# Two attention layers with a mixture of experts: from partly looped stages to straight-line code

**Profiler page.** One profiled execution on the slowest core, in us unless ns is written; L12 is line 12 of the kernel. 1 busy time (PEld: TensorE's weight loads), 2 busy tenths in 40 slices (PEclk: granted clock), 3 DMA queues, 4 the chain that ended last, 5 costly groups with the idle time before them and its releaser, 6 DMA issues. The chain is left out here.

```text
span 865.8 us, 26661 instructions
## 1 busy us (share of the span) xinstructions
PE 675.8 (78%) x8394; PEld 550.5 (64%) x8395; DVE 638.0 (74%) x1918; ACT 548.7 (63%) x1250; POOL 459.8 (53%) x613
## 2 busy tenths in 40 slices
PE   0588787687696305888948999999989898999975
PEld 0577666566575203666737777778767776887863
DVE  5589999999999436433446678888688787888883
ACT  0789886876784102455635577776767676677767
POOL 3334375565665651000026677777757676777550
PEclk9999998998988556899978999999999999999985
DMA  6650010111000011233420000000000000000000
GB/s 177 187 196 22 20 38 29 33 32 30 30 23 16 31 36 53 77 95 99 123 62 26 21 20 26 24 21 24 28 24 19 20 25 23 19 22 27 12 9 15
DMA packets 52220, 39.31 MB, mean 45 GB/s; under 512 B 7192, under 2 KB 48792, under 8 KB 51736
## 3 DMA queue, kind: packets, MB, share of 16 engines
q1 hardware_dynamic: 35216, 24.07, 9.5%
q0 software_dynamic: 4096, 8.40, 3.2%
q10 hardware_dynamic: 12808, 5.65, 2.4%
HBM read 25.38 MB, written 12.71 MB: 44 GB/s over the span
## 5 line engine op out<-in xcount | busy, mean ns | idle before, releaser
L493 POOL TENSOR_TENSOR p_pr<-p_pr,p_rc 128x512 f32<-128x512 f32 x64 | 67.6, 1060 | 66.4 <-DVE p_rc L620 65.5
L441 ACT ACTIVATE p_qm<-ps_q,p_bqm,cst 128x128 f32<-128x128 f32 x256 | 92.7, 467 | 0.8
L1125 PEld LDWEIGHTS p_w<-l_wo,p_oT 128*128 128x128 f32 x512 | 64.6, 204 | 38.7 <-issue 37.1
L1217 POOL DMA_INDIRECT p_gy<-slots_out,p_idx x64 | 67.0, 1047 | 36.2 <-POOL p_idx L1214 26.5
L504 POOL DMA_INDIRECT slots_in<-p_x2k,p_idx x64 | 64.4, 1006 | 38.1 <-POOL p_idx L501 27.3
L1125 PE MATMUL p_w<-l_wo,p_oT 128*128 128x128 f32 x512 | 69.2, 292 | 14.9 <-DVE p_y L1389 14.9
L1248 POOL TENSOR_TENSOR p_vd<-p_vd,l_bv 128x1024 f32<-128x1024 f32 x32 | 75.5, 2358 | 0.0
L320 PE MATMUL ps_s<-p_kb,p_qm 128*128 128x128 f32 x512 | 74.5, 308 | 0.3
L843 PE MATMUL p_psg<-gu,p_xT 128*128 x160 | 59.1, 454 | 17.4 <-issue 13.2
L320 PEld LDWEIGHTS ps_s<-p_kb,p_qm 128*128 128x128 f32 x512 | 71.4, 223 | 1.1 <-issue 0.7
L1118 PE MATMUL p_r<-l_wv,p_cT 128*128 128x512 f32 x128 | 65.9, 627 | 7.5 <-DVE p_kb L1300 7.4
(11 more groups left out here) (207 smaller groups left out, 1908.1 us busy)
## 6 DMA issues: line engine op xcount, KB each, us to landing
p_xe<-slots_in SPq DMA_DIRECT2D x80, 64.0 KB, 1.8
slots_out<-p_ye ACTq DMA_DIRECT2D x80, 64.0 KB, 1.6
p_cT<-in_ctx_twice SPq DMA_DIRECT2D x32, 128.0 KB, 2.1
x_all<-in_x SPq DMA_DIRECT2D x8, 256.0 KB, 6.2
p_cT<-in_ctx_turned SPq DMA_DIRECT2D x32, 64.0 KB, 1.8
out_x<-p_y SPq DMA_DIRECT2D x32, 64.0 KB, 1.5
slots_in<-p_zeros SPq DMA_DIRECT2D x1, 1024.0 KB, 5.1
gu<-in_L_ffn_gate_w SPq DMA_DIRECT2D x1, 1024.0 KB, 6.5
```

Of the source, the lines that this page charges most:

```text
L441: last = act.activation(qm[p][:, :, j, :], ps_q[:, 0, :].rearrange("p (b s) -> p b s", b=2), ACT.Identity, bias=bqm[:, j:j + 1], scale=mas ...
L493: g.tensor_tensor(probs, probs, rc[p][:, 8 * b:8 * b + 8].unsqueeze(2).broadcast_to([P, 8, S]), ALU.mult).then_inc(pr_done, 1)
L1125: last = pe.matmul(ps_w[:, 0:D], oT[p][:, c, :, :], wo[:, c, :], start=(c == 0), stop=(c == HP - 1))
L1217: g.indirect_dma_start(gy[p][k][:, :], None, ybuf, bass.IndirectOffsetOnAxis(ap=idx[p][:, k:k + 1], axis=0)).then_inc(got[p], 16)
```

**Starting point.**

- median of 3 runs: 867.46 us (866.61 to 867.82)
- profiled execution: 867.66 us, span 865.8 us
- granted TensorE clock, mean: 0.909 of full
- TensorE matmul / weight load busy: 675.8 us (78%) / 550.5 us (64%)
- VectorE busy: 638.0 us (74%)
- ScalarE busy: 548.7 us (63%)
- GpSimd busy: 459.8 us (53%)
- chain of work that ended last: PE 22%, issue 9%, DVE 8%, POOL 6%
- instruction queues q8 and q14: 0.75 MB and 0.44 MB

**Computes.**

```python
x = x + _L0_xattn_ref(_layernorm(x), ctx, ctx, ...)   # 16 heads of 8, window wider than S=64
x = x + _L0_ffn_ref(_layernorm(x), router_w, gate_w, up_w, down_w)
x = x + _L1_xattn_ref(_layernorm(x), ctx, ctx, ...)   # 16 heads of 64
x = x + _L1_ffn_ref(_layernorm(x), w1, w2)            # quantized activations and weights, gelu

# _L0_ffn_ref: top 2 of 16 experts, with a capacity of 640
w, idx = lax.top_k(softmax(xf @ router_w), 2)
... # rank of each token in its expert; tokens over capacity are dropped
hidden = silu(xe @ gate_w[e]) * (xe @ up_w[e])
out = (hidden @ down_w[e]) * wbuf
combined = zeros.at[dispatch].add(out)
```

**Modification.**

`turns` no longer makes a loop unless it is asked to, and no call asks: all three stages become straight-line code, with constant addresses and constant semaphore values. The function `expert` is unchanged but for `alone`; in straight-line code it takes its other branch, so each packed word is read by itself, where a tile first needs it. The increments of `passed` (the `alone` calls) go everywhere.

```diff
-def alone(eng, passed):
-    eng.sem_inc(passed, 1)
...
-def turns(eng, total, back, ahead, body, unroll, buffers):
+def turns(eng, total, back, ahead, body, unroll, buffers, looped=False):
     first = back + 4
-    steady = max(0, (total - ahead - first) // unroll)
+    steady = max(0, (total - ahead - first) // unroll) if looped else 0
     for n in range(-ahead, first if steady else total + back):
         body(Tiles(total, None, n, unroll, buffers))
     if steady:
...
                 for i in range(0, U - DOWN if looped else 1, PACK):
                     where = bass.ds(ts.reg * U + start + i, 1) if looped else slice(start, start + 1)
-                    alone(nc.tensor, passed)
                     word = nc.tensor.value_load(table[0:1, 1, where], min_val=0, max_val=E ** PACK - 1)
...
                     ge(pe, sub_done, 2 * t)
-                    alone(pe, passed)
                     for c in range(HP):
...
                     v.wait_ge(st2_done, t + 1)
                     ge(v, x2_done, t - G + 1)
-                    alone(v, passed)
                     v.bn_aggr(mv2[:, p, :], stat2[:, :]).then_inc(mv2_done, 1)
```

More of the change, by code:

```diff
@@ L265, in phase1 @@
         g_step, start_step, rs_step = sem("g_step"), sem("start_step"), sem("rs_step")
-        passed = sem("passed")
         n2, nn = sb("p2_n2", [P, 2, E]), sb("p2_nn", [P, E])
@@ L478, in turn @@
                     ge(g, x2_done, q * G)
-                    alone(g, passed)
                     steps.did("eps2", g.tensor_scalar(rstd2[:, :], mv2[:, :, 1], EPS, None, ALU.add))
```

**Forecast.** Stage 3 was taken as a chain between engines led by TensorE, stage 1 as bounded by VectorE. Gains of 11.8 + 8 + 5 + 3 = 28 us took 867.5 us to about 840 us, between 829 and 851.

**Effect.** Change in run time: -6.0%.

The kernel takes 814.42 us after the change (812.17 to 815.27) against 866.77 us before: a ratio of 0.9395, 95% interval 0.9378 to 0.9412, or 52 us less. The profiled execution of after took 814.3 us, with a span of 812.5 us and a mean granted TensorE clock of 0.914.

A forecast was written before the change was run, and what follows sets the result against it.

The forecast's parts named there:

- Stage 3's loop edges: Stage 3, three edges between four loop passes: the extra 3.94 us read at one vanishes with the loop, about 11.8 us.
- Stage 2: TensorE's idle time at pass edges and loop entry goes, slow clock after edges too, less single word reads: net 8 us.
- Stage 1: VectorE-bound tiles, 8.50 us each looped against 7.94 straight: up to 6.7 us gained, counted as 5 us.
- The unused increments: Short sequencer steps, mostly on engines that wait anyway; those ahead of TensorE's matmuls and VectorE's short chains give 3 us.
- Code fetching: Three times the distinct code stalls engines, say 1 us in each of 44 tiles beyond edge costs: about 870 us; slower 0.04.

**Why the prediction was wrong.**

The direction was right and the forecast gain was about half of what came: a gain of 28 us was forecast, to 840 us, and 52 us were measured, to 814.42 us. The main cause of the gain is the disappearance of the loops: with the loops written out and all else as before, the kernel took 827.21 us, 40 us less than before. The other 13 us come from the unused increments. Three of the four terms failed: the increments (3 us forecast, 13 us measured), stage 2 (8 and 15.8 us) and stage 1 (5 and 12.6 us). Point by point:

**Stage 3's loop edges (11.8 us forecast): right.** The reasoning was that a tile whose turn begins a new pass takes 15.58 us instead of 11.64 us, at three edges. With the loops alone gone, first to last scores of stage 3 fell from 366.39 to 353.88 us, 12.5 us. The three edges took 4.06, 3.07 and 3.82 us more than the 11.52 us of a tile in the middle of a pass, 11.0 us in all, so the one that was read was the longest; the rest of the 12.5 us lies mostly in the first tiles of the stage and at the way into the loop. That the sum came so close is partly luck. The idle time sits on VectorE. Timeline of VectorE before, the first instruction of a turn at two such edges, [idle before]:

```profile
677.41 0.69 DVE L1294 TENSOR_REDUCE p_mx<-p_s 128x8 f32<-128x512 f32 x1 [3.43 <-issue]
...
726.83 0.69 DVE L1294 TENSOR_REDUCE p_mx<-p_s 128x8 f32<-128x512 f32 x1 [3.56 <-issue]
```

**Stage 2 (8 us forecast): the term was sized too low; it measured 15.8 us.** The forecast added the idle time at the edges, 2 us for the way into the loop and 2 us for a slow clock, and took off 3 us for single word reads. The clock and the reads were wrong, as the windows of before around the two inner edges show (stretch; length, busy time and instructions of each engine, granted clock, DMA share, GB/s):

```profile
371.46:376.22 4.76, 1.14 (x8) 0.85 (x7) 0.98 (x4) 1.14 (x6) 0.00 (x0) 1.00 0.19 53
376.22:381.79 5.57, 5.55 (x25) 4.57 (x26) 1.47 (x6) 2.17 (x10) 0.00 (x0) 0.69 0.27 77
381.79:392.96 11.17, 11.17 (x69) 9.22 (x67) 5.38 (x22) 7.66 (x35) 0.00 (x0) 1.00 0.44 123
392.96:397.67 4.71, 1.14 (x9) 0.85 (x7) 0.98 (x4) 1.17 (x6) 0.00 (x0) 1.00 0.19 55
397.67:402.05 4.38, 4.38 (x18) 3.71 (x19) 0.98 (x4) 1.62 (x7) 0.00 (x0) 0.61 0.28 79
```

After each idle stretch the granted clock is 0.69 and 0.61 for some 5 us, and four tiles take 5.57 us and three take 4.38 us, where eleven undisturbed ones take 11.17 us, 1.02 each. So an edge costs its 3.7 us and then 1.3 to 1.5 us of a slower TensorE: 5 us each, 10 us for two. The way into the loop cost another 2.8 us (tile 9 to 10 took 3.66 us before and 0.87 us after), and the way out some 2 us. The forecast also set the word reads against the gain, though the loop had more of them. The loop's idle time at an edge is mostly reads: TensorE's sequencer reads four words in a row there. Reads of the word in the first idle stretch (count, ns, first and last start):

```profile
L814 PEldq TENSOR_LOAD <-table x4: 297/304/308, 372.8 to 375.3; - x4
L814 PEldq SEQ_ASSERT  x4: 18/18/18, 373.4 to 375.8; - x4
```

With their register steps these four fill 372.8 to 375.8 us of the 3.62 us without matmuls. The looped tiles had 12 such reads in three passes, the first four of them at the way in; the same tiles in straight-line code have 8, and those take nothing off on balance: after the change a tile that reads a word takes about 1.47 us and the others 0.94 us, so the mean over tiles 10 to 58 is 49.61 / 48 = 1.03 us, what an undisturbed looped tile took. Why those looped tiles took 1.02 us and not 0.94 us was not tested; register arithmetic is the likely reason. No run kept the loop and changed only its reads.

**Stage 1 (5 us forecast): the step was wrong, not only its size; it measured 12.6 us.** The forecast compared the mean looped tile (8.50 us) with the four straight ones behind the loop (7.94 us), which gave at most 6.7 us, and then took some off, without asking which instruction was longer in the loop. It was above all one of VectorE's: the normalization x2 took 936 ns on average in the loop and 328 ns with only the loops gone, 7.3 us over twelve tiles. On VectorE x2 follows a reciprocal that also releases a multiply on GpSimd, which starts 0.28 us after the reciprocal's start. In straight-line code x2 starts after 0.12 us and slips in ahead of the multiply. In nine of the twelve looped tiles it starts after 0.28 to 0.32 us and runs until the multiply ends; in three of the nine an earlier multiply of GpSimd was late and still running as well. Register arithmetic stands ahead of x2 in the loop (one 57 ns operation on VectorE's sequencer in the trace). That a small delay is enough is shown on straight-line code: three unused increments ahead of x2 raised its mean from 331 to 950 ns and the kernel from 814.4 to 829.1 us, 14.7 us, while the delay itself, 0.29 us in most tiles, comes to 9 us at most. The Trainium skill, "SBUF — State Buffer", section "Who interferes with whom", says that VectorE in its two-port modes and GpSimd share one pair of ports, held for a whole instruction by whichever issues first. The traces agree in the main: the long x2 ends within 0.1 us of the end of GpSimd's multiply. But in five tiles of the delayed kernel x2 starts 0.08 to 0.09 us ahead of the multiply by the trace and still takes 1.2 us, so the start that the trace shows does not settle alone who goes first. Of the other 5 us of stage 1, 0.8 us are two instructions of the routing that moved against the same multiply or away from it, 1.5 us are less idle time of VectorE in the twelve tiles (1.86 against 3.35 us) and 1.6 us lie outside these tiles; the rest was not taken apart.

**The unused increments (3 us forecast, called a guess): wrong step; they measured 13 us.** The reasoning was that they stand on engines that wait anyway. In stages 1 and 2 they do, as far as one execution of each shows: the two straight-line kernels with and without them agree there within 0.25 us, where stage 1 of the same code spreads over 1.65 us. In stage 3 VectorE works in order from the gathered rows to the store tile y, and TensorE's output projection has to wait for y. With six increments in that order of work put back, the kernel took 825.11 us, 10.7 us more than after, and TensorE waited for y 26 times instead of three, mostly 0.39 us. Six steps that lengthen a tile by 0.34 us (11.54 against 11.20 us) are 57 ns each. The wait was in the trace of before (14.9 us in 25 waits of the projection for y, 0.40 us per tile in the straight turns), so the term could have been read there: a chain that ends in a wait of the engine that leads has no free steps. With GpSimd's nine increments a tile put back in that stage the kernel took 817.18 us, 2.1 us more by the ratios, within the noise, and by the trace the stage took 3.0 us more, nearly all in its first five tiles.

**Code fetching (the strongest way to the other side, 870 us): did not happen.** It was that the larger code stalls an engine by 1 us in each of 44 tiles beyond what the edges cost. (Added to 840 us that is 884 us, not 870 us.) The instruction queues moved 1.54 MB instead of 1.19 MB, and "issue" on the last chain fell from 9% to 6% with the loops alone gone, and to 2% with the increments gone too.

The loop edges themselves differ by stage. In stage 3 VectorE does nothing for 3.24 to 3.37 us between its branch and its next step, and instruction packets move just then; queue, packets, MB and share of before in the window 673.8 to 677.5 us, the only packets in it:

```profile
q14 instruction: 2, 0.02, 1.9%
```

The Trainium skill, "Runtime: NRT & Kernel Launch", section "Instruction fetch mechanics", says that instructions are prefetched in sequence and that a taken branch beyond what is loaded makes the engine wait for a fetch. The three edges of stage 3 agree with it. The second packet ends 1.6 us before VectorE goes on, and the profile calls the whole time only "issue", so the rest of it stays open. In stages 1 and 2 no instruction packet stands at an edge, and each engine takes its next step within 0.3 us of its branch; TensorE's idle time in stage 2 is the word reads above.

The granted clock is part of the gain but not a cause by itself: over the looped tiles it was 0.94 before and 1.00 after in stage 2, and 0.98 and 1.00 in stage 3, where TensorE no longer stands idle at edges.

**What to carry to other kernels.**

Where a program holds both looped and straight turns, compare not only their lengths but the mean of each instruction in them: one that is three times longer in one form can name a collision, and a shift of 0.2 us can make or end it. Ask what fills the idle time at a loop edge (here what looks like a code fetch in one stage, and reads of table words in another), and price it with what follows it (the slower clock, the way in and out). Even an instruction that nobody waits for costs its full time when it stands in a chain for which the leading engine waits in every tile, and the waits before the change show which chain that is.

**What the runs showed of the hardware.**

- An increment of a semaphore without a purpose cost about 57 ns of VectorE's chain in stage 3 (0.34 us for six of them a tile). Ahead of x2 in stage 1, three of them put its start off by 0.29 us in most tiles.
- VectorE's 128x128 normalization x2 took 0.29 to 0.35 us where it started 0.11 us or more ahead of GpSimd's second multiply, 1.2 us where it started 0.08 to 0.09 us ahead, and 0.9 to 1.1 us where it started with the multiply or behind it. Where 0.3 us or more of the first multiply was still to run, it took 1.4 to 1.8 us.
- In the loop of stage 3 VectorE took its next step 3.24 to 3.37 us after its branch, with instruction packets in that time; in stages 1 and 2 every engine did so within 0.3 us, without any.
- A read of a word from SBUF into a register took TensorE 0.30 us; four in a row, with their register steps, came 0.8 us apart.
- After 3.6 us without matmuls, TensorE's granted clock, 1.00 before, was 0.61 to 0.69 over the next 4.4 to 5.6 us, so in part of them at the lower of its two levels, 1.2 GHz; after waits of 0.38 us it stayed at 1.00.
